# Score matmuls over 128 rows with zeros, issued ahead of the products with v

**Profiler page.** The page is one execution under the profiler, slowest core; times in us unless marked ns, Lnnn a source line. Parts: engine busy times, 40 slices in busy tenths (PEclk is TensorE's granted clock), DMA queues, the critical chain, the costliest instruction groups (busy, mean ns, idle before and its releaser), DMA issues.

```text
span 1068.8 us, 25000 instructions
## 1 busy us (share of the span) xinstructions
PE 869.6 (81%) x9015; PEld 686.4 (64%) x9015; DVE 742.1 (69%) x2490; ACT 576.8 (54%) x1258; POOL 565.3 (53%) x568
## 2 busy tenths in 40 slices
PE   2447677778999999999999999999999867866564
PEld 1224445556777777777777777777777756755464
DVE  1566777466877787787877778787777586565552
ACT  1357675445666676666666667666674213222222
POOL 4256454344777768676676867667664222221110
PEclk9855559799999999999999999999999989988877
DMA  4679996463767686677866777775764120000100
GB/s 137 168 148 237 212 218 158 110 122 67 143 126 146 120 141 132 132 147 133 138 122 132 138 125 146 133 138 118 130 106 71 59 91 11 20 23 21 32 20 21
DMA packets 319520, 122.67 MB, mean 115 GB/s; under 512 B 274716, under 2 KB 312612, under 8 KB 319396
## 3 DMA queue, kind: packets, MB, share of 16 engines
q1 hardware_dynamic: 319396, 121.07, 56.2%
HBM read 45.53 MB, written 8.39 MB: 50 GB/s over the span
## 4 chain that ended last, share of the span: by engine, by line
PE 49%; DVE 19%; ACT 9%; issue 8%; POOL 6%; DMA 5%; SPq 2%; POOLq 0%; DVEq 0%; ACTq 0%
PE psU L735 14%; PE psY L735 11%; PE psG L735 7%; PE ps L735 4%; PE psV L735 4%; DMA p_turn<-p_parts 4%; PE psT L735 3%; DVE ps L1081 3%; POOL hp_lo L520 2%; ACT p L618 2%; ACT p_parts L626 2%; PE psM L735 2%; POOL p_parts L528 2%; DVE th_ga_h L1176 2%; PE psV L895 2%
## 5 line engine op out<-in xcount | busy, mean ns | idle before, releaser
L528 POOL TENSOR_TENSOR p_parts<-p,p_parts 128x512 f16<-128x512 f32 x256 | 296.0, 1157 | 180.9 <-ACT p_parts L626 163.7
L520 POOL TENSOR_TENSOR hp_lo<-th_ga_h,hp_hi 128x512 f16<-128x512 f32 x128 | 149.0, 1164 | 171.0 <-ACT hp_hi L650 171.0
L735 PE MATMUL psU<-xT,w_gu 128*128 128x256 f16 x1536 | 195.6, 279 | 44.3 <-DVE th_ga_h L1176 32.3
L735 PE MATMUL psG<-xT,w_gu 128*128 128x256 f16 x1536 | 194.7, 278 | 14.6 <-issue 4.6
L735 PEld LDWEIGHTS psU<-xT,w_gu 128*128 128x128 f16 x1536 | 143.0, 99 | 87.9 <-DVE th_ga_h L1176 41.2
L735 PE MATMUL psY<-w_dn,hp_hi 128*128 128x256 f16 x1024 | 185.3, 276 | 11.1 <-POOL hp_lo L520 11.1
L735 PEld LDWEIGHTS psG<-xT,w_gu 128*128 128x128 f16 x1536 | 143.7, 99 | 54.7 <-issue 30.1
L618 ACT ACTIVATE p<-psT,exp_bias 128x256 f32<-128x256 f32 x256 | 107.2, 470 | 112.1 <-DVE exp_bias L1085 111.9
L626 ACT ACTIVATE p_parts<-p 128x512 f16<-128x512 f32 x256 | 161.6, 631 | 7.4 <-DMA p_turn<-p_parts 6.3
L1081 DVE CUSTOM_DVE_ANT_0 ps<-ps,mask_in 128x256 f32<-128x256 f32 x256 | 104.2, 448 | 84.4 <-PE ps L735 83.5
L618 ACT ACTIVATE p<-ps,exp_bias 128x256 f32<-128x256 f32 x256 | 107.2, 470 | 96.8 <-DVE exp_bias L1085 96.0
(11 more groups left out here) (154 smaller groups left out, 1109.1 us busy)
## 6 DMA issues: line engine op xcount, KB each, us to landing
mask_in<-in_mask_Bx2048x_ff SPq DMA_DIRECT2D x32, 256.0 KB, 3.1
part_scratch<-parts SPq DMA_DIRECT2D x16, 384.0 KB, 3.1
q_stack<-part_scratch SPq DMA_DIRECT2D x64, 96.0 KB
k_stack<-part_scratch SPq DMA_DIRECT2D x64, 96.0 KB
stage<-in_L_ffn_gate_w SPq DMA_DIRECT2D x8, 512.0 KB, 4.4
stage<-in_L_ffn_up_w SPq DMA_DIRECT2D x8, 512.0 KB, 4.4
stage<-in_L_ffn_down_w SPq DMA_DIRECT2D x8, 512.0 KB, 4.7
p_turn<-p_parts SPq DMA_TRANSPOSE x256, 3.4
```

What stands on the lines that cost most here:

```text
L520: pool.tensor_tensor(hp_lo[:, u % 2, :], hb32[:, u % 2, :], hp_hi[:, u % 2, :], ALU.subtract).then_inc(s["h_split"], 1)
L528: pool.tensor_tensor(p_parts[:, g % 4, 1, :, :], p32[:, g % 3, :, :], p_parts[:, g % 4, 0, :, :], ALU.subtract).then_inc(s["plo_done"], 1)
L735: return pe.matmul(out_, lhsT, rhs, start=start, stop=stop, skip_group_check=shares_bank)
```

**Starting point.**

| | before |
|---|---|
| median of 3 runs | 1066.92 us |
| profiled execution, its own time | 1070.54 us |
| its span | 1068.8 us |
| mean granted TensorE clock | 0.906 |
| PE busy (x9015) | 869.6 us, 81% |
| DVE busy | 742.1 us, 69% |
| ACT busy | 576.8 us, 54% |
| POOL busy | 565.3 us, 53% |
| chain that ended last | PE 49%, DVE 19%, ACT 9%, issue 8%, POOL 6%, DMA 5% |
| stage 200 to 880 us | PE 624.2, DVE 519.8, ACT 417.8, POOL 437.3 us, clock 0.98 |
| stage 60 to 130 us | PE 45.6, DVE 46.9, ACT 44.3, POOL 37.0 us, clock 0.50, DMA 0.93 |

**Reference program.**

```python
x = x + tanh(g_xattn[0]) * L0_xattn(layernorm(x), ctx, ctx, mask, Wq, bq, Wk, bk, Wv, bv)
x = x + tanh(g_ffn[0])   * L0_ffn(layernorm(x), router_w, gate_w, up_w, down_w)     # 8 experts, top-p
x = x + tanh(g_xattn[1]) * L1_xattn(layernorm(x), ctx, mask2)
x = x + tanh(g_ffn[1])   * L1_ffn(layernorm(x), gate_up_proj, down_proj)

def L0_xattn(...):                        # 32 batches, 8 heads, 8 channels a head, 256 x 256 scores
    q, k, v = heads(Wq @ in_q + bq), heads(Wk @ in_k + bk), heads(Wv @ in_k + bv)
    scores = einsum('bhnd,bhmd->bhnm', q, k) / sqrt(8) + mask
    return einsum('bhnm,bhmd->bhnd', softmax(scores), v)
```

**Patch.** A half's queries get a block of their own in `q_stack`, whose other rows are set to zero once; `k_stack` is set to one once, so that every row holds a number before the loads write theirs. The scores read all 128 rows of both. `p32` goes from three buffers to two. On TensorE the scores of head g+1 are issued in slot g, between the down unit and the products with v; those of head 0 stand ahead of the steps.

```diff
-        q_stack = eb("q_stack", [P, 2, 2, 4, D], BF16)
+        q_stack = eb("q_stack", [P, 2, 2, 2, 4, D], BF16)
...
-        p32 = eb("p32", [P, 3, 2, 256], F32)
+        p32 = eb("p32", [P, 2, 2, 256], F32)
...
             def load_stacks(par, q, piece):
                 sp.wait_ge(s["parts_stored"], 16 * (q + 1))
+                if q < 2:
+                    sp.wait_ge(s["stacks_set"], 2)
+                    sp.wait_ge(s["q_zeroed"], q + 1)
...
-                    q_stack[lo + 24 * i:lo + 24 * i + 24, par, :, :, :].rearrange("r b h n -> r (b h n)"),
+                    q_stack[lo + 24 * i:lo + 24 * i + 24, par, hh, :, :, :].rearrange("r b h n -> r (b h n)"),
...
+            pool.memset(k_stack[:, :, :, :, :], 1.0).then_inc(s["stacks_set"], 1)
             pool.memset(v_parts[:, :, :, :, :], 1.0).then_inc(s["stacks_set"], 1)
...
-                pool.tensor_tensor(p_parts[:, g % 4, 1, :, :], p32[:, g % 3, :, :], p_parts[:, g % 4, 0, :, :],
+                pool.tensor_tensor(p_parts[:, g % 4, 1, :, :], p32[:, g % 2, :, :], p_parts[:, g % 4, 0, :, :],
                                    ALU.subtract).then_inc(s["plo_done"], 1)
...
-                if g >= 3:
-                    act.wait_ge(*low_done(g - 3))
+                if g >= 2:
+                    act.wait_ge(*low_done(g - 2))
...
-                    last = mm(score_bank(g)[:, nt, :], q_stack[64 * hh:64 * hh + 56, par, b2, hp, nt * P:nt * P + P],
-                              k_stack[64 * hh:64 * hh + 56, par, b2, hp, :])
+                    last = mm(score_bank(g)[:, nt, :], q_stack[:, par, hh, b2, hp, nt * P:nt * P + P],
+                              k_stack[:, par, b2, hp, :])
...
                 for i in range(8):
-                    if g < 8 * B:
-                        scores(g)
...
                     if u2 is not None:
                         unit_down(u2, half)
+                    if g + 1 < 8 * B:
+                        scores(g + 1)
                     if 4 <= g <= 8 * B + 3:
                         times_v(g - 4)
...
+            scores(0)
             for n in steps:
                 step(n)
...
             dve.sem_inc(s["w_split"], 2)
+            dve.memset(q_stack[:, 0, :, :, :, :], 0.0).then_inc(s["q_zeroed"], 1)
...
             norm1(1)
+            dve.memset(q_stack[:, 1, :, :, :, :], 0.0).then_inc(s["q_zeroed"], 1)
```

More of the change, by code:

```diff
@@ L124, in build @@
         bd = sb("bd", [P, P], F32)
-        names = """x01_loaded ln01_in pow01_done stacks_set bias_set bias_turned biasT_ready x_loaded
+        names = """x01_loaded ln01_in pow01_done stacks_set q_zeroed bias_set bias_turned biasT_ready x_loaded
             small_loaded stage0_loaded stage1_loaded stage2_loaded ctx0_loaded ctx1_loaded
@@ L338, in load_stacks @@
                 if i == 0:
-                    sp.dma_start(q_stack[lo + 48:lo + 56, par, :, :, :].rearrange("r b h n -> r (b h n)"),
+                    sp.dma_start(q_stack[lo + 48:lo + 56, par, hh, :, :, :].rearrange("r b h n -> r (b h n)"),
                                  src[0][2]).then_inc(s[f"stack{par}_loaded"], 16)
@@ L489, in _ @@
                 cut_qk(0, piece)
-            pool.wait_ge(s["stacks_set"], 1)
+            pool.wait_ge(s["stacks_set"], 2)
             for piece in range(4):
@@ L614, in exps @@
                 act.wait_ge(s["bias_done"], g + 1)
-                if g >= 3:
-                    act.wait_ge(*low_done(g - 3))
+                if g >= 2:
+                    act.wait_ge(*low_done(g - 2))
                 for nt in range(2):
-                    act.activation(p32[:, g % 3, nt, :], score_bank(g)[:, nt, :], ACT.Exp, bias=exp_bias[:, g % 2, nt:nt + 1], scale=-1.0
+                    act.activation(p32[:, g % 2, nt, :], score_bank(g)[:, nt, :], ACT.Exp, bias=exp_bias[:, g % 2, nt:nt + 1], scale=-1.0
                                    ).then_inc(s["exp_done"], 1)
@@ L625, in p_high @@
                     act.wait_ge(*turned(g - 4))
-                act.activation(p_parts[:, g % 4, 0, :, :], p32[:, g % 3, :, :], ACT.Copy).then_inc(s["phi_done"], 1)
+                act.activation(p_parts[:, g % 4, 0, :, :], p32[:, g % 2, :, :], ACT.Copy).then_inc(s["phi_done"], 1)
             def x_high(q):
```

**Predicted.** Between about 200 and 880 us TensorE was taken to set the pace. From 1066.9 us, minus 42 (rows), minus 8 (half step ahead), plus 8 (lost p32 buffer), came about 1025 us, range 1003 to 1051.

**Outcome.** Run time went down by 3.4%.

The changed kernel took 1029.79 us, the median of four runs (1027.77 to 1032.60); the kernel before took 1066.87 us beside it. The ratio is 0.9662, with a 95% interval of 0.9624 to 0.9700: 37 us less, faster.

What follows compares the result with a forecast made beforehand.

Steps and rivals of the forecast that it cites:

- The 0.2 us are the narrow matmuls: TensorE, around each head's scores: going from 128 rows to 56 and back costs 0.2 us, gone with 128 rows.
- 0.2 x 210 heads = 42 us: TensorE, about 200 to 880 us: 0.2 us saved at each of about 210 heads, 42 us less.
- 8 us for the half step: Scores out from behind the products with v and their transpose waits; VectorE starts each head's maxima earlier: 8 us less.
- 8 us back for the third p32 buffer: With two p32 buffers an exponential waits for GpSimd's subtraction two heads back; 1.1 us slack sometimes used up: 8 us more.
- Nothing before 200 us and after the scores: Stages before 200 us (slow clock, full of DMA) and after 880 us (no scores) should hardly move.

**Why the time was near the forecast, and its terms were not.**

The main cause of the 37 us is that each half of the change shortens the time of a head by itself: the wider score matmuls take 0.2 us a head off TensorE's own work, and the earlier place of the scores takes away most of TensorE's waits for the other engines. With the wider matmuls alone the kernel took 1053.36 us (ratio 0.9876, interval 0.9834 to 0.9917), 13 us less than before. With the earlier place alone it took 1049.28 us (ratio 0.9833, interval 0.9792 to 0.9874), 18 us less. Both had two p32 buffers. Together they brought 37 us (ratio 0.9662, 0.9624 to 0.9700). The product of the two ratios is 0.971, or 31 us; with intervals this wide it is not shown that either half is worth more beside the other.

What each half does is seen between 300 and 700 us, where the granted clock is 1.00 (0.98 in one of the four hundreds of the changed kernel). These are the totals of busy time over that stretch, in turn of the kernel before, the one with the wider matmuls alone (the rows), the one with the earlier place alone (the order), and the changed one; what is missing to 400 is TensorE's idle time:

```profile
sum 400.00, PE 378.75 PEld 303.30 DVE 315.05 ACT 268.18 POOL 288.49; mean PE 94.69 PEld 75.82 DVE 78.76 ACT 67.05 POOL 72.12
```

```profile
sum 400.00, PE 364.96 PEld 307.32 DVE 323.30 ACT 272.03 POOL 290.75; mean PE 91.24 PEld 76.83 DVE 80.82 ACT 68.01 POOL 72.69
```

```profile
sum 400.00, PE 392.30 PEld 300.39 DVE 327.34 ACT 279.16 POOL 298.79; mean PE 98.08 PEld 75.10 DVE 81.83 ACT 69.79 POOL 74.70
```

```profile
sum 400.00, PE 374.47 PEld 326.24 DVE 338.81 ACT 284.31 POOL 303.76; mean PE 93.62 PEld 81.56 DVE 84.70 ACT 71.08 POOL 75.94
```

TensorE's idle time was 21.3, 35.0, 7.7 and 25.5 us, and 138, 139, 143 and 145 heads passed (a quarter of the entries of VectorE's maxima, 552, 556, 572 and 580). With the rows alone, 13.8 us of what TensorE had saved came back as idle time, and one head more got through. TensorE now stood waiting for VectorE's up multiplication (14.1 us), GpSimd's low halves (10.7 us) and the gate multiplication (3.7 us). These stand in program order behind the maxima, exponentials and subtractions of the heads, and those begin with the scores. With the order alone, the scores came before the products with v and their waits, TensorE's waits for VectorE and GpSimd fell from 19.0 to 5.8 us, and five heads more got through, each still with its 0.2 us. With both, the idle time rose again by 17.8 us over the order alone, and two more heads passed.

Counted per head, the wider matmuls took TensorE's busy time from 2.74 to 2.63 us without the earlier place and from 2.74 to 2.58 us with it, and its idle time rose from 0.15 to 0.25 us and from 0.05 to 0.18 us. So in this stretch most of the saving came back as idle time in either order of the scores: one head more got through without the earlier place, two with it.

More of what the wider matmuls bring lies between 200 and 300 us; until about 250 us the weights are still being transposed there. In that stretch 26, 30, 27 and 31 heads passed (104, 120, 108 and 124 entries, in the same turn of kernels), at granted clocks of 0.93, 1.00, 0.93 and 1.00. Four heads more are about 12 us, and 0.2 us for each of some 30 heads is only 6. The clock differed as well: a unit of twelve matmuls took 2.30 us at 228.19 us of the kernel before and 1.47 us at 228.95 us of the changed one. At one and the same clock of 0.97, 28 heads passed in the kernel before with two buffers, 28.75 in the changed kernel with 64 rows and 29.5 with 72. Whether the wider matmuls raised the clock here, or these single profiled executions differ by chance, was not tried.

**The 0.2 us are the narrow matmuls: right.** I read a score pair of 0.32 us instead of 0.22 and a unit of 1.42 instead of 1.32 us as the price of going from 128 rows to 56 and back. With 128 rows they took 0.22 and 1.32 us in the changed kernel, and 0.23 and 1.31 us with the scores at their old place. With 64 rows the changed kernel took 1046.76 us, with 72 rows (and most products of the second half's heads left out) 1030.78 and with 120 rows 1028.84 (ratio 0.9645). With 64 rows the idle times stand at the pairs of rows 0 to 63 and of rows 64 to 127 alike. So the cost belongs to matmuls that fit in one half of the rows, not to unfilled rows. The Trainium skill, TensorEngine Tiling (Array Packing), Key Properties, has the rule, "Changing tiling mode (not just tile) drains the TensorE"; its modes are of 128, 64 and 32 rows, and the step between 64 and 72 rows here agrees with it.

**0.2 x 210 heads = 42 us: the step that failed.** I counted 0.2 us saved on TensorE for each of 210 heads, and turned a saving of one engine into time at full rate. The chain did run through TensorE for whole slots, but only for 49% of the span, and the loop through VectorE, ScalarE and GpSimd was close behind: at one place of the chain it took 5.02 us from one head's scores to those two heads on, where two slots of TensorE without waits were 4.78. With the rows alone TensorE's share of the chain fell to 29%. The term measured 13 us alone and 20 us on top of the order (1049.28 to 1028.84 us, the latter with 120 rows and on the same chip), and between 300 and 700 us only one head and two heads.

**8 us for the half step: mis-sized the other way.** I had allowed 8 us for scores that no longer stand behind the products with v. That was the right mechanism, and it measured 18 us alone, and 25 us on top of the rows (1053.36 to 1028.84 us, likewise). The page of before had the waits to read it from, 32.3 us for the up multiplication and 11.1 us for the low halves, of which I took a small part without a reason:

```profile
L735 PE MATMUL psU<-xT,w_gu 128*128 128x256 f16 x1536 | 195.6, 279 | 44.3 <-DVE th_ga_h L1176 32.3
L735 PE MATMUL psY<-w_dn,hp_hi 128*128 128x256 f16 x1024 | 185.3, 276 | 11.1 <-POOL hp_lo L520 11.1
```

With the earlier place alone they were 23.6 and 1.1 us.

**8 us back for the third p32 buffer: did not come.** The kernel before with two buffers took 1068.06 us, ratio 1.0000, interval 0.9976 to 1.0024. I had set 8 us for exponentials that wait for the subtraction two heads back. The slack of 1.1 us that I read held: 1.2 us in the changed kernel, which shows only 2.5 us of such waits in 400 us.

**Nothing before 200 us and after the scores: held.** Counted by VectorE's maxima, by 200 us the kernel before had done 52 heads (209 entries) and the changed one 53 (212). From the start of the last maxima to the end of the span it was 254.4 us before and 257.3 after. The gain lies between the two.

The sum came within 5 us of the measured time because 29 us too much for the rows (42 against 13 alone) stood against 17 us too little for the order (8 against 25 on top of the rows) and 8 us of loss that did not come. That was luck: the total held, the split did not.

**What to carry to other kernels.**

- A saving on the busiest engine is worth its full size only while the loop through the other engines is shorter than that engine's own round. Before counting the saving for every round, see which share of the chain that engine has and how long it already waits for the loop. Then look for the producer that can be issued earlier; here that was worth 18 us by itself, and the saving on the busiest engine 13.
- A pair of matmuls that reads 56 or 64 rows among matmuls of 128 cost 0.2 us a visit. Zeros in the other rows, written once, removed it at no cost in columns.
- In an in-order queue, put the instruction whose result feeds the long loop in front of the one that waits for an old transfer.

**What the runs showed of the hardware.**

The step lies between 64 and 72 rows: two 256-column matmuls among neighbours of 128 rows cost 0.2 us more at 64 rows, and nothing at 72, 120 or 128. The cost shows as two idle times of 0.21 us of the weight loads, one going in and one coming out, where a load otherwise starts 0.1 us after the one before. Of these 0.42 us together 0.2 us is net cost: the slot without waits went from 2.59 us (483.53 us, the scores, to 486.12 us, the next ones, with 56 rows) and 2.60 us (484.76 to 487.36 us, with 64 rows) to 2.39 us. In the kernel before, where the scores followed the short products with v, the idle time before them did not show at 502.46 us and the one behind them did, 0.21 us; the slot to the next scores, at 505.04 us, was 2.58 us all the same.

I had not expected that the clock would matter so little early on. VectorE's maxima in stretches of the kernel before and of the one with two buffers (stretch, length, busy us and entries, granted clock, DMA share, GB/s):

```profile
70.00:130.00 60.00, 18.89 (x87) 0.50 0.97 213
```

```profile
70.00:130.00 60.00, 17.49 (x81) 1.00 0.98 209
```

At the half level of the clock (1.2 GHz) 22 heads passed, at the full one (2.4 GHz) 20, with the DMA engines busy for 97 and 98% of the time in both. TensorE's clock did not set the pace there. Nor does the time of whole executions go with it: of 13 runs of the kernel before on one chip, the one with a mean granted clock of 0.909 took 1068.37 us, and the twelve with 0.960 to 0.966 took 1061.67 to 1072.31 us.
